# The feed-forward stage's first steps woven into the last steps of attention

### What is the reference?

```python
x = x + cross_attention(layernorm(x), ctx_1024)
x = x + self_attention(layernorm(x))       # 16 heads of 8, softmax over 32 keys
xf = layernorm(x)                          # feed-forward block
logits = xf @ router_w + router_b
topk_vals, topk_idx = jax.lax.top_k(logits, 2)
gates = softmax(logits where chosen, else -inf)
routed = [(silu(xf @ w1[e]) * (xf @ w3[e])) @ w2[e] for e in range(8)]
shared = [(silu(xf @ s1[e]) * (xf @ s3[e])) @ s2[e] for e in range(2)]
x = x + sum(gates[:, e] * routed[e]) + sum(shared)
```

### What was edited?

`merged` takes a third stage with its own start and depth, and all four engines pass `feed` (GpSimd `gate`) to it in place of a pipeline of its own. TensorE and ScalarE begin `feed` in the attention step with index 34, behind that step's own work; on TensorE this is the step that makes the last values' product (L1025). VectorE and GpSimd begin one step earlier by their own count. The waits for the whole of attention become waits by tile, or move to the step that first uses a shared PSUM bank. ScalarE's table load for Silu (1.28 us in the profile) moves from behind attention into its step 33, behind the last Exp.

```diff
--- before.py
+++ after.py
@@ -22,6 +22,7 @@
 POS_AT = 13
 MERGE = TILES + 1
 POOL_HEADS = 3
+FEED = TILES + 2
 PR = 4
 HG = P // S
 POS = 2 * S - 1
@@ -271,14 +272,16 @@
             for i in range(TILES + depth):
                 step(i, i % unroll, lambda k, i=i: 0 <= i - k < TILES)
 
-        def merged(first, first_depth, second, start, second_depth):
-
-            for i in range(start + TILES + second_depth):
+        def merged(first, first_depth, second, second_at, second_depth, third, third_at, third_depth):
+
+            for i in range(second_at + third_at + TILES + third_depth):
+                a, f = i - second_at, i - second_at - third_at
                 if i < TILES + first_depth:
                     first(i, i % 2, lambda k, i=i: 0 <= i - k < TILES)
-                if i >= start:
-                    a = i - start
+                if 0 <= a < TILES + second_depth:
                     second(a, a % 2, lambda k, a=a: 0 <= a - k < TILES)
+                if f >= 0:
+                    third(f, f % 2, lambda k, f=f: 0 <= f - k < TILES)
 
         def rounds(eng, body, total, ring=2):
 
@@ -474,8 +477,6 @@
                     pool.tensor_tensor(z_sb[:, slot, :].rearrange("p (h j) -> p h j", h=HEADS), sc[:, slot, :].rearrange("p (h j) -> p h j", h=HEADS),
                                        mx[:, slot, :].unsqueeze(2).broadcast_to([P, HEADS, S]), ALU.subtract).then_inc(z_done, 1)
 
-            merged(cross, 7, attend, MERGE + 2, 2)
-
             def gate(i, slot, on):
                 if on(0):
                     pool.wait_ge(ve3_done, i + 1)
@@ -486,7 +487,7 @@
                     pool.tensor_tensor(sgg[:, slot, :].rearrange("p (e n) -> p e n", e=EXPERTS), sg[:, slot, 0:FR].rearrange("p (e n) -> p e n", e=EXPERTS),
                                        gates[:, slot, :].unsqueeze(2).broadcast_to([P, EXPERTS, HID]), ALU.mult).then_inc(sgg_done, 1)
 
-            pipeline(pool, gate, 2)
+            merged(cross, 7, attend, MERGE + 2, 2, gate, FEED - 1, 2)
 
         @block.scalar
         def _(act):
@@ -571,9 +572,8 @@
                     act.activation(e_sb[:, other, :], z_sb[:, other, :], ACT.Exp, scale=1.0 / math.sqrt(HD)).then_inc(e_done, 1)
                 if i + MERGE - POS_AT < TILES:
                     keep_positions(i + MERGE - POS_AT)
-
-            merged(cross, POS_AT + 1, attend, MERGE, 5)
-            act.activation(warm[:], half[:], ACT.Silu)
+                if is_step(i, TILES + 1):
+                    act.activation(warm[:], half[:], ACT.Silu)
 
             def feed(i, slot, on):
                 other = (slot + 1) % 2
@@ -599,7 +599,7 @@
                         act.wait_ge(w3_ps, i - 1)
                     act.activation(x3t[:, slot, :], bank[6][:, 0:P], ACT.Copy).then_inc(x3t_done, 1)
 
-            pipeline(act, feed, 5)
+            merged(cross, POS_AT + 1, attend, MERGE, 5, feed, FEED, 5)
 
         @block.vector
         def _(dve):
@@ -768,8 +768,6 @@
                     dve.wait_ge(a_ps, i - 5)
                     dve.wait_ge(xb_done, i - 5)
                     dve.tensor_tensor(at(x_all, i - 6), a_ps_t, at(x_all, i - 6), ALU.add).then_inc(x_att, 1)
-            merged(cross, 9, attend, MERGE + 2, 6)
-
             def feed(i, slot, on):
                 other = (slot + 1) % 2
                 L = lg[:, slot, :]
@@ -811,8 +809,7 @@
                     dve.wait_ge(gt_done, i - 1)
                     dve.tensor_tensor(cmp_gt[:, slot], cmp_gt[:, slot], cmp_eq[:, slot], ALU.add).then_inc(cmp_done, 1)
                 if on(0):
-                    if is_step(i, 0):
-                        dve.wait_ge(x_att, TILES)
+                    dve.wait_ge(x_att, i + 1)
                     dve.bn_stats(st3[:, slot, :], at(x_all, i)).then_inc(st3_done, 1)
                 if on(2):
                     dve.wait_ge(cmp_done, i - 1)
@@ -839,7 +836,7 @@
                         dve.wait_ge(sgg_done, i - 3)
                     dve.scalar_tensor_tensor(gates[:, slot, :], rank[:, slot, :], 2.0, share[:, slot, :], ALU.is_lt, ALU.mult).then_inc(gates_done, 1)
 
-            pipeline(dve, feed, 5)
+            merged(cross, 9, attend, MERGE + 2, 6, feed, FEED - 1, 5)
 
         @block.tensor
         def _(pe):
@@ -1028,13 +1025,14 @@
                 if j + MERGE - POS_AT < TILES:
                     positions(j + MERGE - POS_AT)
 
-            merged(cross, POS_AT, attend, MERGE, 6)
-
-            pe.wait_ge(x_att, TILES)
-            pe.wait_ge(late_weights_in, 16)
-
             def feed(j, slot, on):
                 other = (slot + 1) % 2
+                if is_step(j, 0):
+                    pe.wait_ge(late_weights_in, 16)
+                    pe.wait_ge(sc_done, TILES)
+                    pe.wait_ge(et_done, TILES)
+                if is_step(j, 2):
+                    pe.wait_ge(cn_done, TILES)
                 if on(3):
                     pe.wait_ge(h_done, j - 2)
                     if on(4):
@@ -1061,12 +1059,14 @@
                 if on(3):
                     if on(4):
                         pe.wait_ge(x_out, j - 3)
+                    else:
+                        pe.wait_ge(x_att, TILES)
                     for c in range(CHUNKS):
                         last = mm(bank[5][:, 0:D], ht[:, other, c * P:(c + 1) * P], W("w2")[:, c * D:(c + 1) * D],
                                   start=(c == 0), stop=(c == CHUNKS - 1))
                     last.then_inc(f_ps, 1)
 
-            pipeline(pe, feed, 3)
+            merged(cross, POS_AT, attend, MERGE, 6, feed, FEED, 3)
 
 
 def position_table():
```

### What did one profiled run look like?

The page is one execution under the profiler, slowest core; times in us unless marked ns, Lnnn a source line. Parts: engine busy times, 40 slices in busy tenths (PEclk is TensorE's granted clock), DMA queues, the critical chain, the costliest instruction groups (busy, mean ns, idle before and its releaser), DMA issues.

```text
span 460.7 us, 18885 instructions
## 1 busy us (share of the span) xinstructions
PE 430.3 (93%) x7202; PEld 336.3 (73%) x7202; DVE 353.5 (77%) x1457; ACT 218.8 (47%) x613; POOL 244.9 (53%) x465
## 2 busy tenths in 40 slices
PE   7899999999999999998889888886899999999996
PEld 7888999988888888885445556654477677677674
DVE  6787888876677767766556678874699999999994
ACT  1123444444454444544467767765244344444442
POOL 6756666666655566545556577772333344443331
PEclk9899999999999999998589999999799999999999
DMA  5986333355434669352336554200000000000000
GB/s 148 252 230 185 99 98 98 97 140 160 127 108 142 166 194 262 105 140 67 93 123 175 153 160 121 70 5 1 0 14 17 19 19 17 18 19 12 20 19 23
DMA packets 50409, 45.09 MB, mean 98 GB/s; under 512 B 3792, under 2 KB 42384, under 8 KB 50192
## 3 DMA queue, kind: packets, MB, share of 16 engines
q1 hardware_dynamic: 49920, 43.79, 33.4%
q10 hardware_dynamic: 400, 0.10, 0.1%
HBM read 31.19 MB, written 10.58 MB: 91 GB/s over the span
## 4 chain that ended last, share of the span: by engine, by line
PE 87%; DVE 4%; issue 3%; ACT 2%; DMA 2%; POOL 0%; SPq 0%; ACTq 0%; DVEq 0%; POOLq 0%
PE psum L1065 8%; PE psum L1054 6%; PE psum L1055 6%; PE psum L938 6%; PE psum L867 6%; PE psum L868 6%; PE psum L969 5%; PE psum L990 4%; PE psum L1009 4%; PE psum L1043 4%; PE psum L1051 3%; PE psum L934 3%; PE psum L1015 3%; PE psum L918 3%; PE psum L949 3%
## 5 line engine op out<-in xcount | busy, mean ns | idle before, releaser
L482 POOL TENSOR_TENSOR arena<-arena,half 128x1 f32<-128x1 f32 x32 | 17.5, 548 | 83.5 <-DVE arena L832 83.5
L867 PE MATMUL psum<-arena 128*128 128x129 f32 x256 | 49.9, 276 | 0.6 <-DMA arena<-piece_scratch 0.6
L868 PE MATMUL psum<-arena 128*128 128x129 f32 x256 | 49.5, 274 | 0.0
L726 DVE SCALAR_TENSOR_TENSOR arena<-row_sb,arena,psum 128x128 f32<-128x128 f32 x128 | 36.8, 381 | 15.8 <-PE psum L938 15.7
L474 POOL TENSOR_TENSOR arena<-arena 128x512 f32<-128x512 f32 x32 | 33.5, 1047 | 27.3 <-issue 12.5
L426 POOL TENSOR_TENSOR arena<-arena,half 128x1 f32<-128x1 f32 x32 | 17.5, 548 | 50.6 <-DVE arena L685 50.6
L505 ACT ACTIVATE pos_st<-psum 128x512 f32<-128x512 f32 x32 | 19.1, 597 | 51.8 <-PE psum L969 51.8
L1065 PE MATMUL psum<-w_sb,arena 128*128 128x128 f32 x320 | 41.1, 275 | 1.7 <-ACT arena L585 1.7
L867 PEld LDWEIGHTS psum<-arena 128*128 128x128 f32 x256 | 40.3, 197 | 1.0 <-DMA arena<-piece_scratch 1.0
L1065 PEld LDWEIGHTS psum<-w_sb,arena 128*128 128x128 f32 x320 | 38.4, 192 | 2.9 <-ACT arena L585 2.2
L868 PEld LDWEIGHTS psum<-arena 128*128 128x128 f32 x256 | 38.7, 191 | 0.0
(11 more groups left out here) (149 smaller groups left out, 1231.0 us busy)
## 6 DMA issues: line engine op xcount, KB each, us to landing
arena<-in_ctx_main SPq DMA_DIRECT2D x32, 512.0 KB
pos_scratch<-pos_st SPq DMA_DIRECT2D x32, 256.0 KB, 3.4
pos_sb<-pos_scratch SPq DMA_DIRECT2D x64, 128.0 KB, 2.9
k_blk<-k_all SPq DMA_DIRECT2D x64, 32.0 KB
out_x<-x_all SPq DMA_DIRECT2D x32, 64.0 KB, 1.5
pos_sb<-in_mask SPq DMA_DIRECT2D x1, 1028.0 KB, 5.3
arena<-piece_scratch SPq DMA_DIRECT2D x64, 9.1 KB
w_sb<-in_weights SPq DMA_DIRECT2D x1, 964.0 KB, 6.9
```

What stands on the lines that cost most here:

```text
L726: dve.scalar_tensor_tensor(t_sb[:, slot, b, :], ROW("xbv"), g_sb[:, slot, b, D:GW], t_bank[:, b * D:(b + 1) * D], ALU.mult, ALU.add).then_ ...
L867: mm(o, c_sb[:, slot, b, 0, 0:D], c_sb[:, slot, b, 0, :], start=n == 0, stop=False)
L868: mm(o, c_sb[:, slot, b, 1, 0:D], c_sb[:, slot, b, 1, :], start=False, stop=False)
```

### How long did it take before?

| | before |
|---|---|
| time, median of 3 runs | 461.91 us (461.82 to 462.28) |
| profiled execution, its time / its span | 462.44 / 460.7 us |
| TensorE products busy (of the span) | 430.3 us (93%) |
| VectorE / ScalarE / GpSimd busy | 353.5 / 218.8 / 244.9 us |
| chain that ended last | PE 87%, DVE 4%, issue 3%, ACT 2%, DMA 2% |

### Did it help?

Change in run time: -1.4%.

The changed kernel takes 455.65 us, the median of four runs (454.24 to 457.39), against 461.87 us for four runs of the kernel before (461.58 to 462.28). The ratio is 0.9862 with a 95% interval from 0.9842 to 0.9882: faster by 6.2 us (5.5 to 7.3 us). The profiled execution took 455.03 us and has a span of 453.2 us, 7.5 us less than before (460.7).

A forecast was written before the change was run, and what follows sets the result against it. It took a chain through TensorE, ScalarE and VectorE as the bound at the seam; 0.6 + 0.9 + 3.1 + 4.6 = 9.2 us against 14.1 saves 4.9, plus 0.5 overlap gives 5.4: 456.5 us, range 454.2 to 459.8.

The forecast's parts named there:

- ScalarE's table load for Silu: At the seam, ahead of a copy TensorE needs: the load of 1.28 us, hidden before, was to cost 0.6 us.
- An earlier steady state moves the end one for one: From 332 us on TensorE is busy throughout (4.00 of 4.00 us), so starting that stretch earlier ends the kernel equally earlier.
- The sum at the seam: From the last values' product to the last filling step's end: 14.1 us becomes 9.2, 4.9 saved; overlapping copies make it 5.4.
- The two filling steps: Feed-forward filling steps of products on TensorE at the seam: 2.3 us each at full clock, 4.6 us together.
- unsure term: TensorE's granted clock at the woven stretch: if it falls, two filling steps cost about 4 us more, leaving 1 to 2.
- The first transpose and the attention steps: At the seam: about 0.9 us to the first normalised tile's transpose, 3.1 for three attention steps, 0.5 back from overlapping copies.
- The way to no gain: Clock falls and queued feed work on VectorE and ScalarE delays each last attention step 0.6 us or more: about 462.5 us.

### Why was the prediction right, and which of its terms were off?

"The seam" here is the stretch from the start of the last tile's four transposes in attention to the start of the first full feed-forward step, the first that does all its parts.

**The main cause.** The kernel is faster because the first filling steps of the feed-forward stage run beside the last steps of attention, so that the first full feed-forward step begins 4.55 us sooner after the last tile's transposes in attention: 12.71 us in place of 17.26. With the feed-forward steps moved behind attention again, and all else of the change kept (ScalarE's early table load too), that distance was 19.04 us and the kernel took 465.45 us against 462.52 us for the kernel before on the same chip. So the finer waits and the new loop alone give nothing.

**It is not the clock.** The kernel before had a thin stretch at the seam (TensorE busy 0.63 of 3.00 us) and a granted clock near half behind it. A rival reading was that the change pays by keeping the clock up. It doesn't: the changed kernel's clock falls too, to 0.57 from 316 to 320 us, behind a thin stretch of its own (0.89 of 2.00 us). Short lists of products of zeros that nothing reads, put into TensorE's waits, held the clock at 1.00 in both kernels. Then the distance was 15.72 us without the weaving and 11.20 us with it: a difference of 4.52 us, as good as the 4.55 us measured with the clock falling. The half clock costs either kernel's seam 1.5 us, so it cancels. The times bear this out in the main: with the clock held, the medians on one chip were 460.00 us without the weaving and 456.01 us with it, 4.0 us apart. At full clock, the first normalised tile reaches TensorE 9.17 us after the last tile's transposes without the weaving (313.19 to 322.36) and 4.25 us with it (314.47 to 318.72): 4.92 us gained. From there to the first full step it takes 6.55 and 6.95 us: 0.40 us given back. With the weaving the last attention steps stand between the filling steps there; without it, 0.43 us of the 6.55 is a wait of the first full step for VectorE, which the woven kernel does not have. That is the whole of the 4.52 us.

**An earlier steady state moves the end one for one: right.** The prediction read this from TensorE being busy 4.00 of 4.00 us from 332 to 336 us. In the kernel before this lasts until 445 us (length, TensorE's busy time, then the columns as in the page's rows by stretch):

```profile
332.00:445.00 113.00, 112.87 (x616) 79.90 (x616) 105.87 (x501) 50.13 (x168) 43.69 (x56) 1.00 0.06 17
```

From the first full step to the end it takes 128.7 to 129.4 us in all eight kernels that were profiled (the two of the change and six variants), although their seams run from 11.20 to 19.04 us.

**The sum at the seam: predicted 5.4 us, measured 4.55 us.** The prediction counted from the end of the last values' product in attention to the first full step, with 8.7 us left of 14.1 us; measured were 8.80 us (315.73 to 324.53). That these two agree so closely is luck: one term was put in the wrong place, and two others were off in opposite ways.
- ScalarE's table load for Silu was priced at 0.6 us behind the values' product. It acts ahead of it: TensorE waits 1.13 us for the copy that the load delays, against 0.37 us with the load moved two attention steps later. So the values' product itself ends 3.91 us after the last tile's transposes begin, not 3.15 as before: 0.76 us that the count left out, since it started at the product.
- The two filling steps were priced at 2.3 us each, at full clock. The second took 2.28 us (322.03 to 324.31), the first 3.53 us (317.48 to 321.01), most of it at the half clock. The prediction had named the clock as its unsure term, with about 4 us if both steps ran near half speed, and kept it out of the likeliest case. Only the first did; with the clock held at 1.00 by products of zeros the seam was 1.51 us shorter.
- The first transpose and the attention steps were priced at 0.9 + 3.1 - 0.5 = 3.5 us; measured were 0.63 + 1.12 + 1.02 + 0.22 = 2.99 us.

The way to no gain that the prediction named, feed-forward work that delays attention's hand-overs by 0.6 us or more a step, did not come about on TensorE: behind the values' product it waited 0.41 and 0.43 us for ScalarE's copies, against 0.37 us each before. Attention as a whole does end later, 13.8 us after the last tile's transposes begin in place of 7.3, but the first full step doesn't wait for that.

The Trainium skill's page "ScalarE: Activation LUTs", section "What ACT_TABLE_LOAD costs", gives about 1283 ns for the load and about 1380 ns for a drain with it. The trace agrees on the load (1.28 us, from 313.12). It shows no drain here: the copy ahead ended at 313.11, and the next activation began at 314.42.

**Why the time fell by more than the seam.** The medians differ by 6.2 us (5.5 to 7.3), the profiled spans by 7.5 us, of which 2.33 us lie ahead of the seam, in work that the change doesn't touch, and 0.62 us behind it. The start of the last tile's transposes varies over eight profiled kernels from 311.09 to 314.47 us. Both ends contradict the idea that weaving shortens this part: the earliest is the kernel with the feed-forward steps put behind attention again, the latest is a woven one. It goes with the clock in the middle of the kernel. Busy time from 207 to 240 us (the granted clock is the third number from the end, ahead of the DMA share and GB/s), for the kernel before and the changed one:

```profile
207.00:240.00 33.00, 26.99 (x697) 16.80 (x695) 17.93 (x58) 16.70 (x42) 18.12 (x38) 0.74 0.31 90
```

```profile
207.00:240.00 33.00, 26.29 (x746) 16.05 (x739) 19.50 (x61) 18.28 (x45) 19.13 (x40) 0.84 0.34 103
```

Of the eight, the two kernels with 0.74 reach the last tile's transposes at 314.15 and 314.47 us, the two with 0.79 at 313.19 and 313.24, the four with 0.84 between 311.09 and 312.75. From 212 to 214 us TensorE has a thin stretch in every kernel (0.82 of 2.00 us before, 0.47 after). In seven of the eight the clock falls in it or right behind it; in the changed kernel with long lists of zeros it falls only behind a second one (0.47 of 2.00 us from 222 to 224 us). How long it stays down differs from profile to profile, though no change acts there. What decides that was not tried.

So the profiles support 4.55 us as the change's own part. The times of the four kernels with products of zeros, short and long lists, go with their seams: against the kernel before on the same chip they moved by -6.03, -2.04, -4.95 and +0.91 us, the seams by -6.06, -1.54, -5.10 and +0.81 us. The changed kernel moved by 1.7 us more than its seam (-6.22 and -4.55), the one with the feed-forward steps behind attention by 1.15 us more (+2.93 and +1.78). That is left open, with the scatter of several microseconds between runs of one kernel (454.24 to 457.39 us) as the likely reason and not as a shown one. So the forecast of 456.5 us came as near to 455.65 us as it did in part by luck: the seam gave less than the 5.4 us predicted, and the time fell by more than the seam.

### What carries over to other kernels?

Where one pipelined stage ends and the next begins, count what the bound engine waits for: the drain of one stage, the chain to the first input of the next, and its filling steps. Weaving the two gained here about the time by which that first input came sooner (4.9 us), less what was given back behind it (0.4), and it moved the end one for one because the next stage kept the engine busy for 113 us behind the seam. Look also at what else moves with the seam: a table load that was hidden behind a wait held TensorE up by 0.76 us where it now stood ahead of a copy that TensorE needed; moved two steps later it gave back 0.6 us of the seam, and nothing that the times can show.

To tell a gain of overlap from a gain of clock, hold the clock at one level in both kernels with products that nothing reads, and compare again. Size such lists by the duration in the profile: too long, they delay the work that they should bridge.

### What did the runs show of the hardware?

- In the changed kernel the clock fell although no wait of TensorE at the seam was longer than 1.13 us; the engine had been busy 0.89 of 2.00 us from 314 to 316 us at 1.00, and 316 to 320 us was granted 0.57. The Trainium skill's page "TensorE: Matmul & The Clock Gate", section "HAM oscillation — how this bites in real kernels", tells of the clock falling again in one long wait for a DMA between bursts of products. This trace shows a fall without such a wait, behind several short ones.
- With products of zeros in TensorE's waits at the seam the clock stayed at 1.00 from 310 to 334 us in all four kernels that had them, also in the two with short lists, where TensorE was busy 13.75 of 15.72 and 10.49 of 11.20 us.
- A float32 product of 128 columns shows as two instructions and took 0.23 us in a list at full clock (18 in 4.18 us).
